# Macaron block on eight cores: feed-forward in plain fp32, sums made on TensorE, norms from PSUM, first chunk of tokens ahead

## The chip, the cores and the metric

The kernel runs on all 8 cores of one Trainium2 chip. Each core takes one of the 8 sequences of 512 tokens with 128 features; the cores exchange nothing. The time is in microseconds of device time, of the slowest core, and lower is better. Cores 0 to 3 are one die, 4 to 7 the other.

## The reference

For each sequence, in fp32:

```
x = x + 0.5 * ffn(layernorm(x))
x = x + attention(layernorm(x))       # with a norm of its own, gamma, beta, 16 causal heads of 64, output bias
x = x + 0.5 * ffn(layernorm(x))

ffn(y)       = (silu(y @ Wg.T) * (y @ Wu.T)) @ Wd.T      # hidden 384; int32 weights times 1/127
attention(y) : q, k, v = y @ Wqkv.T ; softmax(causal(q k.T / 8)) v ; then @ Wout.T + b_out
```

## The kernel before

The 512 tokens are two chunks of 256, each two tiles of 128. The first feed-forward treats chunk 0 and then 1, the second chunk 1 and then 0 (`chunk_of`, L181). A norm (`norm`, L448) is two statistics, two aggregates and a variance on VectorE, a power of -1/2 on GpSimd (`factors`, L239), and a scaling of the two tiles on VectorE (`normed`, L453). TensorE transposes the result into PSUM. ScalarE rounds it to fp32r (`xT_hi`), VectorE makes the rest (`xT_lo`), and every product of gate and up is the sum of two fp32r products (`gate_up`, L631). ScalarE applies silu (`silu`, L309), VectorE multiplies (`hidden`, L468), TensorE forms the down product in plain fp32 (`down`, L646), and VectorE scales it and adds the residual in memory (`ffn_add`, L473).

Attention has 8 pairs of heads with 3 steps each, 24 steps in 12 rounds of two. A step is scores on TensorE, maxima on VectorE, exponentials on ScalarE, a normalisation on GpSimd, transposes on TensorE, and copies on ScalarE and VectorE; after the third, values and output products. Each engine runs a list written out by hand, in order; semaphores join them. Round r takes the scores of steps 2r+2 and 2r+3 and the transposes of steps 2r and 2r+1. Ahead of round 0 stand the projections of pair 0 in plain fp32 (`early_products`, L685), scores of steps 0 and 1, the projections of pair 1 as three fp32r products each (`split_product`, L608), and two of the four products that make the values of the first 8 heads (`early_values`, L692); the third stands in round 0, the fourth in round 1. Later projections lie in the rounds (`PROJECTED`, L141). They need the weights as a high part, made by ScalarE (`qk_weights_hi`, L314), and a low part, by GpSimd (`qk_weights_lo`, L243). ScalarE does its four between the activations of the first feed-forward and in front of attention, GpSimd three of them ahead of attention's norm and one in round 0.

The bias is added to the residual on GpSimd (`add_bias`, L248), each pair's output to it on VectorE (`add_output`, L537), the last two pairs by `add_late` (L543). The tail is the second feed-forward. All loads are issued by SyncE: the two chunks of x, the gate, up and down weights, the vectors, and then attention's weights. `warm` (L618) issues products of zeros, which keep TensorE occupied.

Of the kernel before, what the change touches and what calls it, by code (L numbers as in the profile page):

```python
# [10 lines left out]
P = 128  # L11
SEQ = 512
QT = SEQ // P
CHUNKS = 2
# [22 lines left out]
def build_program(nc):  # L37
# [10 lines left out]
    with ctx:  # L48
# [3 lines left out]
        def sem(name):  # L52
# [18 lines left out]
        wffn = sb("wffn", [P, 2 * HID], FP32R)  # L71
        wdown = sb("wdown", [P, HID])
# [13 lines left out]
        xT_hi = sb("xT_hi", [P, CHUNKS, CT], FP32R)  # L86
        xT_lo = sb("xT_lo", [P, CHUNKS, CT], FP32R)
# [22 lines left out]
        b_c = [[bank[0], bank[1]], [bank[7], bank[2]]]  # L110
        b_gu = [[bank[2], bank[5], bank[6], bank[3], bank[4], bank[7]],
                [bank[6], bank[1], bank[0], bank[3], bank[4], bank[5]]]

        b_last = [bank[1][:, 0:CT], bank[7][:, CT:]]
        b_late = [bank[0][:, 0:CT], bank[6][:, 0:CT]]
# [46 lines left out]
        ffn_weights_ready = sem("ffn_weights_ready")  # L162
# [3 lines left out]
        xT_done, xT_hi_ready, xT_lo_ready = sem("xT_done"), sem("xT_hi_ready"), sem("xT_lo_ready")  # L166
        gate_up_done, silu_ready, hidden_ready = sem("gate_up_done"), sem("silu_ready"), sem("hidden_ready")
        down_done, ffn_added = sem("down_done"), sem("ffn_added")
        xaT_done, xa_ready, xa_hi_ready, xa_lo_ready, bias_added = sem("xaT_done"), sem("xa_ready"), sem("xa_hi_ready"), sem("xa_lo_ready"), sem("bias_added")
        early_done, early_q_ready, early_k_ready, early_v_ready = sem("early_done"), sem("early_q_ready"), sem("early_k_ready"), [sem("early_v_ready0"), sem("early_v_ready1")]  # L170
# [28 lines left out]
        def _(sp):  # L199
# [13 lines left out]
            for c in range(CHUNKS):  # L213
                load_x(c)
            for i in range(3):
                load_ffn(i)
# [8 lines left out]
            for m in (CHUNKS, CHUNKS + 1):  # L225
                sp.wait_ge(ffn_added, m + 1)
                sp.dma_start(chunk(out_d, chunk_of(m)), chunk(xres, chunk_of(m))).then_inc(stored, 16)
# [3 lines left out]
        def _(pool):  # L231
# [11 lines left out]
            def qk_weights_lo(i):  # L243
                pool.wait_ge(wqk_hi_ready, i + 1)
# [3 lines left out]
            def add_bias(c):  # L248

                pool.wait_ge(normed_ready, CHUNKS + c + 1)  # L250
                pool.tensor_tensor(chunk(xres, c), chunk(xres, c), bout[:, :], ALU.add).then_inc(bias_added, 1)
# [3 lines left out]
            factors(1)  # L255
            pool.memset(mask[:, :], 0.0).then_inc(mask_ready, 1)
# [8 lines left out]
            pool.wait_ge(bias_loaded, 16)  # L265
            for c in range(CHUNKS):
                add_bias(c)
# [10 lines left out]
            normalise(0)  # L278
            normalise(1)
            for r in range(ROUNDS - 1):  # L280
                if r == 0:
                    qk_weights_lo(3)
                if r == 1:
# [8 lines left out]
        def _(act):  # L292
# [6 lines left out]
            def weights_hi(i):  # L299
                cols = slice(i * HID, (i + 1) * HID)  # L300
                act.wait_ge(ffn_loaded[i], 16)
                act.activation(wdown[:, :] if i == 2 else wffn[:, cols], wffn_i[:, cols], ACT.Copy).then_inc(ffn_weights_ready, 1)

            def input_hi(m):
                f, c = m // CHUNKS, chunk_of(m)
                act.wait_ge(xT_done, m + 1)
                act.activation(xT_hi[:, c, :], b_c[f][c][:, 0:CT], ACT.Copy).then_inc(xT_hi_ready, 1)
# [10 lines left out]

            weights_hi(0)
            weights_hi(1)  # L320
            input_hi(0)
            weights_hi(2)
            qk_weights_hi(0)
            silu(0, 0)
            input_hi(1)
            silu(0, 1)
            silu(0, 2)
            qk_weights_hi(1)
            silu(1, 0)
            silu(1, 1)  # L330
            qk_weights_hi(2)
            silu(1, 2)
            load_table(ACT.Exp)
            qk_weights_hi(3)
            act.wait_ge(v_loaded[1], 16)
            act.activation(wv_hi[:, :], wv[:, value_cols(1)], ACT.Copy).then_inc(wv_hi_ready, 1)

            def attn_input(c):
                act.wait_ge(xaT_done, c + 1)
                act.activation(chunk(xa_f, c), b_c[0][c][:, 0:CT], ACT.Identity, bias=beta, scale=gamma).then_inc(xa_ready, 1)  # L340

            def early_queries(c):
                act.wait_ge(early_done, 2 * c + 1)
                act.activation(chunk(q_sb[0], c), (b_x, b_t[1])[c][:, 0:CT], ACT.Copy, scale=SM_SCALE).then_inc(early_q_ready, 1)
# [37 lines left out]
            attn_input(0)  # L382
            attn_input(1)
            early_queries(0)
# [3 lines left out]
            act.wait_ge(early_done, 5)  # L388
            act.activation(q_sb[1][:, :], b_x[:, :], ACT.Copy, scale=SM_SCALE).then_inc(early_q_ready, 1)
            exponentials(1, 0)  # L390
            exponentials(1, 1)
            act.wait_ge(early_done, 7)
            act.activation(v_sb[:, 0, 0, :], b_t[1][:, :], ACT.Copy).then_inc(early_v_ready[0], 1)
            for r in range(ROUNDS - 1):
# [20 lines left out]
                if r == 1:  # L415
                    act.wait_ge(early_done, 10)
                    act.activation(v_sb[:, 0, 3, :], b_o[:, :], ACT.Copy).then_inc(early_v_ready[0], 1)
# [7 lines left out]
            for m in (CHUNKS, CHUNKS + 1):  # L425
                input_hi(m)
                for j in range(HJ):
                    silu(m, j)

        @block.vector  # L430
        def _(dve):
            def stats(i):
                c = norm_chunk(i)
                for t in range(TC):
                    last = dve.bn_stats(bnst[:, i, t, :], xres[:, (c * TC + t) * P:(c * TC + t + 1) * P])  # L435
# [17 lines left out]
            def normed(i):  # L453
                c = norm_chunk(i)
                dve.wait_ge(factors_ready, i + 1)
                for t in range(TC):
                    last = dve.tensor_scalar(xn[:, i, t * P:(t + 1) * P], xres[:, (c * TC + t) * P:(c * TC + t + 1) * P],
# [5 lines left out]
            def input_lo(m):  # L463
                f, c = m // CHUNKS, chunk_of(m)
                dve.wait_ge(xT_hi_ready, m + 1)
                dve.tensor_tensor(xT_lo[:, c, :], b_c[f][c][:, 0:CT], xT_hi[:, c, :].bitcast(FP32), ALU.subtract).then_inc(xT_lo_ready, 1)

            def hidden(m, j):  # L468
                f, i = m // CHUNKS, chunk_of(m) * HJ + j
                dve.wait_ge(silu_ready, HJ * m + j + 1)  # L470
                dve.tensor_tensor(h_f[:, i, :], h_f[:, i, :], b_gu[f][i][:, CT:], ALU.mult).then_inc(hidden_ready, 1)  # L471

            def ffn_add(m):  # L473
                f, c = m // CHUNKS, chunk_of(m)
                dve.wait_ge(down_done, m + 1)
                dve.scalar_tensor_tensor(chunk(xres, c), b_c[f][c][:, CT:], FFN_SCALE, chunk(xres, c),
                                         ALU.mult, ALU.add).then_inc(ffn_added, 1)
# [5 lines left out]
            normed(0)  # L483
            input_lo(0)
# [406 lines left out]
```

## Time and profile before

| | us |
|---|---|
| median of 3 runs | 125.93 |
| lowest and highest run | 125.37, 126.4 |
| the profiled execution, its own time | 126.11 |
| its span on the slowest core, core 3 | 124.3 |
| VectorE, ScalarE and GpSimd busy in it | 75.3, 71.1, 46.8 |

The span goes from the first to the last instruction on a core; the execution's own time holds what lies around it too. A busy time is the sum over the instructions of an engine. A matmul of plain fp32 stands in the trace as two records, one of fp32r or bf16 as one. "Idle before" an instruction is the time in which its engine did nothing, with what it waited for.

### The profile page before, as it was taken

To read this page: it belongs to the slowest core of one execution; us is meant where nothing else is said; L and a number is where in the kernel's file an instruction comes from. 1 tells how busy PE (TensorE), PEld (TensorE's weight loads), DVE (VectorE), ACT (ScalarE), POOL (GpSimd) and SP (SyncE) were. 2 spreads that over 40 slices of the span, in tenths; PEclk is the share of its full clock that TensorE was granted. 3 is DMA by queue.
4 is the path that set the end of the run, shared out by engine and by line. 5 is a ranking of instruction groups with operands and counts; after the bars stand their busy time and mean duration, and the time that the engine had idled before them with its cause. 6 is when DMAs were issued, how large, how long until landed. Compare 5 with 4: busy or idle time off the path is not lost.

```text
span 124.3 us, 2461 instructions; the slowest of 8 cores (121.5 to 124.3 us)
## 1 busy us (share of the span) xinstructions
PE 111.8 (90%) x852; PEld 80.9 (65%) x852; DVE 75.3 (61%) x263; ACT 71.1 (57%) x206; POOL 46.8 (38%) x87
## 2 busy tenths in 40 slices
PE   5979668999999999999999999999999988936991
PEld 2349536555737597885669697566868677824990
DVE  0735584687696936629892763987393771248541
ACT  4083954195858892872978195388646393442330
POOL 3523650169195680260349035045707035022000
PEclk9999996899999999999999999999999999999599
DMA  2899500000000000000000000000000000000002
GB/s 86 184 226 256 237 3 0 0 8 0 0 3 0 5 3 0 0 5 0 0 0 0 5 0 0 3 0 8 0 0 0 0 5 0 0 0 0 5 0 84
DMA packets 2316, 3.50 MB, mean 28 GB/s; under 512 B 384, under 2 KB 1408, under 8 KB 2304
## 3 DMA queue, kind: packets, MB, share of 16 engines
q1 hardware_dynamic: 2304, 3.34, 9.6%
q8 instruction: 7, 0.11, 0.4%
q14 instruction: 5, 0.04, 0.1%
HBM read 3.08 MB, written 0.26 MB: 27 GB/s over the span
## 4 chain that ended last, share of the span: by engine, by line
PE 57%; ACT 14%; DVE 13%; DMA 7%; SPq 3%; issue 2%; POOL 1%; ACTq 0%; DVEq 0%
PE bank L758 13%; PE bank L615 11%; PE bank L714 10%; ACT prob L353 8%; DMA wqk<-w_qk 7%; PE bank L781 6%; ACT pt L361 4%; PE bank L653 3%; PE bank L693 3%; DVE bank L517 3%; PE bank L690 3%; PE bank L609 2%; PE bank L611 2%; PE bank L610 2%; DVE bnst L435 2%
## 5 line engine op out<-in xcount | busy, mean ns | idle before, releaser
L275 POOL TENSOR_SCALAR prob<-prob,rrec 128x128 f32<-128x128 f32 (+2 forms) x64 | 32.9, 532 | 43.4 <-DVE rrec L523 43.1
L353 ACT ACTIVATE prob<-bank,negm 128x128 f32<-128x128 f32 (+2 forms) x64 | 33.3, 535 | 19.0 <-DVE negm L517 17.3
L517 DVE CUSTOM_DVE_ANT_0 bank<-bank,mask 128x128 f32<-128x128 f32 (+2 forms) x64 | 29.3, 518 | 0.0
L529 DVE COPY pt<-bank 128x384 f32<-128x384 f32 (+1 forms) x24 | 14.4, 600 | 17.7 <-PE bank L615 17.7
L615 PE MATMUL bank<-ident,prob 128*128 128x128 f32 x160 | 22.0, 276 | 1.1 <-ACT pt L361 1.1
L714 PE MATMUL bank<-k,q 64*128 64x128 f32 (+3 forms) x128 | 21.6, 456 | 0.4
L615 PEld LDWEIGHTS bank<-ident,prob 128*128 128x128 f32 x160 | 18.0, 141 | 4.3 <-ACT pt L361 1.6
L758 PEld LDWEIGHTS bank<-pt,v 128*64 128x64 f32 x288 | 16.1, 137 | 5.1 <-issue 3.1
L758 PE MATMUL bank<-pt,v 128*64 128x128 f32 (+1 forms) x288 | 19.2, 287 | 0.0
L361 ACT ACTIVATE pt<-bank 128x384 f32<-128x384 f32 (+1 forms) x24 | 12.9, 536 | 7.0 <-PE bank L615 7.0
L714 PEld LDWEIGHTS bank<-k,q 64*128 64x128 f32 x128 | 9.7, 186 | 8.5 <-issue 3.4
L353 ACT ACTIVATION_READ_ACCUMULATOR prob<-bank,negm 128x1 f32 x64 | 13.6, 212 | 0.0
L523 DVE RECIPROCAL rrec<-rsum 128x2 f32<-128x2 f32 (+1 forms) x24 | 4.0, 168 | 9.4 <-ACT prob L353 9.4
L781 PE MATMUL bank<-wo,o 128*128 128x128 f32 x64 | 8.9, 282 | 0.2 <-ACT o L375 0.2
L653 PE MATMUL bank<-wdown,h_f 128*128 128x128 f32 x48 | 8.0, 318 | 1.1 <-DVE h_f L471 1.1
L517 DVE DVE_READ_ACCUMULATOR2_ANT negm<- 128x1 f32 x64 | 8.9, 140 | 0.0
L781 PEld LDWEIGHTS bank<-wo,o 128*128 128x128 f32 x64 | 7.9, 191 | 1.5 <-ACT o L375 1.2
L471 DVE TENSOR_TENSOR h_f<-h_f,bank 128x256 f32<-128x256 f32 x12 | 5.0, 421 | 6.5 <-ACT h_f L312 6.2
L241 POOL TENSOR_TENSOR rstd<-vareps,minus_half 128x2 f32<-128x2 f32 x6 | 4.2, 701 | 12.3 <-DVE vareps L446 12.2
L653 PEld LDWEIGHTS bank<-wdown,h_f 128*128 128x128 f32 x48 | 7.3, 226 | 1.6 <-DVE h_f L471 1.5
L620 PE MATMUL bank<-zero_bf 128*128 128x512 bf16 x18 | 6.6, 524 | 1.3 <-POOL zero_bf L233 1.3
L609 PE MATMUL bank<-xa_lo,wqk_hi 128*128 128x512 f32 x14 | 7.4, 528 | 0.3
(70 smaller groups left out, 129.4 us busy)
## 6 DMA issues: line engine op xcount, KB each, us to landing
wqk<-w_qk SPq DMA_DIRECT2D x4, 256.0 KB, 8.3
wffn_i<-w_ffn SPq DMA_DIRECT2D x3, 192.0 KB, 5.0
wv<-w_v SPq DMA_DIRECT2D x2, 256.0 KB, 7.7
wo<-w_o SPq DMA_DIRECT2D x1, 512.0 KB, 6.8
xres<-x SPq DMA_DIRECT2D x2, 128.0 KB, 2.7
out<-xres SPq DMA_DIRECT2D x2, 128.0 KB, 1.7
bout<-b_out SPq DMA_DIRECT2D x1, 128.0 KB, 8.4
vec<-vectors SPq DMA_DIRECT2D x1, 1.0 KB, 4.8
```

The costliest lines, as they stand in the source:

```text
L275: last = pool.tensor_scalar(cols, cols, stat(rrec, s, i, h), 1.0, ALU.mult, ALU.mult)
L353: last = act.activation(prob[h][:, s % PROBS, cols], b_s[s % 2][h][:, cols], ACT.Exp, bias=stat(negm, s, i, h), scale=-1.0, accum_out=stat ...
L361: act.activation(pt[0][:, s % PTS, 0:cols_of(s)], b_t[0][:, 0:cols_of(s)], ACT.Copy).then_inc(pt_ready[0], 1)
L517: last = dve.tensor_tensor_reduce(tile, tile, mask[:, SEQ - P * (q + 1):], scale=-1.0, scalar=-MASKED, op0=ALU.add, op1=ALU.min, accum_out ...
L529: dve.tensor_copy(pt[1][:, s % PTS, 0:cols_of(s)], b_t[1][:, 0:cols_of(s)]).then_inc(pt_ready[1], 1)
L609: pe.matmul(dst, lhs[0], rhs[1], start=start, stop=False)
L615: last = pe.transpose(dst[:, t * P:(t + 1) * P], src[:, t * P:(t + 1) * P], ident[:, :])
L620: pe.matmul(into[:, :], zero_bf[:, 0:P], zero_bf[:, :], start=True, stop=True)
L653: last = pe.matmul(b_c[f][c][:, CT + t * P:CT + (t + 1) * P], h_f[:, i, t * P:(t + 1) * P], wdown[:, j * P:(j + 1) * P], start=(j, t) == ( ...
L714: last = pe.matmul(b_s[s % 2][h][:, block_cols(s, i)], q_sb[n % 2][half(h), q * P:(q + 1) * P], k_sb[n % 2][half(h), 0:(q + 1) * P], start ...
L758: last = pe.matmul(into[half(h), dst], v_sb[:, g, kt, head * DH:(head + 1) * DH], pt[h][:, s % PTS, src], start=start and kt == 0, stop=st ...
L781: last = pe.matmul(into[:, t * P:(t + 1) * P], o_sb[n % 2][:, q * P:(q + 1) * P], wo[:, n, :], start=start and t == 0, stop=stop and t == ...
```

## The change

- The feed-forward's inputs are copied once, in fp32 (`input_copy`), and gate and up are plain fp32 products; for a chunk the three gates come first, then the three ups. The weights are fp32: ScalarE converts gate, VectorE up, GpSimd down.
- The residual enters PSUM as a product with the identity (`residual`), at the second feed-forward with the bias as a second one; the down products, and in the tail the last outputs, are added there. The 0.5 and the weights' scales are applied in `hidden`.
- The second and third norm read that sum in PSUM; ScalarE copies it to memory (`copy_sum`).
- x and weights are loaded in the order x0, gate, x1, up, down.
- Chunk 0 goes ahead: its norm of attention, transposes, first projections and scores of step 0 are issued before chunk 1's. Three of the value products stand ahead of round 0, the fourth in round 0.
- The conversions of the query, key and second value weights move behind the exponential table's load: ahead of round 0, and into rounds 0, 1, 3 and 4. GpSimd makes both parts of group 0.
- In the tail, 8 and 2 warming products stand around the transposes; elsewhere some are dropped.

```
             for c in range(CHUNKS):
-                load_x(c)
-            for i in range(3):
-                load_ffn(i)
+            load_x(0); load_ffn(0); load_x(1); load_ffn(1); load_ffn(2)      (five lines)
 GpSimd
             factors(0)
             factors(1)
+            pool.wait_ge(normed_ready, 2)
+            pool.wait_ge(ffn_loaded[2], 16)
+            pool.tensor_copy(wffn[:, 2 * HID:], wffn_i[:, 2 * HID:]).then_inc(down_weights_ready, 1)
...
-            for i in range(3):
-                qk_weights_lo(i)
+            pool.tensor_copy(wqk_hi[:, group_cols(0)], wqk[:, group_cols(0)]).then_inc(first_wqk_hi_ready, 1)
+            qk_weights_lo(0)
...
             normalise(0)
+            qk_weights_lo(1)
             normalise(1)
             for r in range(ROUNDS - 1):
+                if r in (1, 4):
+                    qk_weights_lo({1: 2, 4: 3}[r])
 ScalarE
+            act.activation(wffn[:, 0:HID], wffn_i[:, 0:HID], ACT.Copy).then_inc(gate_weights_ready, 1)
+            input_copy(0)
             silu(0, 0)
             silu(0, 1)
+            input_copy(1)
             silu(0, 2)
+            for j in range(HJ):
+                silu(1, j)
             load_table(ACT.Exp)
...
             attn_input(0)
+            copy_sum(0, 0)
+            early_queries(0)
             attn_input(1)
+            copy_sum(0, 1)
             early_queries(1)
             exponentials(0, 0)
             exponentials(0, 1)
+            (copy of value tile 0)
+            qk_weights_hi(1)
+            exponentials(1, 0)
             (copy of the queries of pair 1)
             exponentials(1, 1)
+            (copy of value tile 1; wv_hi)
 VectorE
             norm(0, FFN_EPS)
+            normed(0)
             norm(1, FFN_EPS)
+            dve.tensor_copy(wffn[:, HID:2 * HID], wffn_i[:, HID:2 * HID]).then_inc(up_weights_ready, 1)
             normed(1)
             for j in range(HJ):
+                hidden(0, j)
+            dve.wait_ge(sum_done, 1)
             norm(a, ATTN_EPS)
+            hidden(1, 0)
+            hidden(1, 1)
+            normed(a)
+            hidden(1, 2)
+            dve.wait_ge(sum_done, 2)
             norm(b, ATTN_EPS)
             normed(b)
+            early_keys(0)
+            maxima(0, 0)
+            maxima(0, 1)
+            early_keys(1)
+            attn_split(0)
+            attn_split(1)
+            maxima(1, 0)
+            maxima(1, 1)
 TensorE, first feed-forward
+            gates(0, 0, 1, 2)
+            residual(0, 0)
+            ups(0, 0, 1, 2)
             ffn_input(1)
             down(0, 0)
+            gates(1, 0, 1, 2)
+            residual(0, 1)
             down(0, 1)
             down(0, 2)
+            ups(1, 0, 1, 2)
             down(1, 0)
             down(1, 1)
 TensorE, start of attention
             attn_input(0)
+            down(1, 2)
+            warm(2, b_s[1][1])
             early_products(0)
+            warm(1, b_s[1][1])
             scores(0)
+            early_values(0, b_o).then_inc(early_v_done, 1)
+            attn_input(1)
             early_products(1)
             scores(1)
             (six split products of pair 1)
             (two value products)
 TensorE, tail
             pe.wait_ge(o_ready, LAST)
+            residual(1, 1)
+            residual(1, 0)
             outputs(LAST - 1, 1, b_sum[1][1])
...
             outputs(LAST, 0, b_sum[1][0], stop=True).then_inc(out_done, 1)
+            warm(8, bank[3])
             ffn_input(a)
+            warm(2, bank[3])
+            gates(a, 0, 1, 2)
+            ups(a, 0, 1, 2)
             ffn_input(b)
             down(a, 0)
+            gates(b, 0, 1, 2)
             down(a, 1)
+            ups(b, 0, 1, 2)
             down(a, 2)
             for j in range(HJ):
                 down(b, j)

+            def residual(f, c):
+                pe.matmul(b_sum[f][c], ident[:, :], chunk(xres, c), start=True, stop=False)
+                if f == 1:
+                    pe.matmul(b_sum[f][c], ident[:, :], bout[:, :], start=False, stop=False)
```

## Rows read from the trace of the kernel before

**Rows 1.** The page, busy time and share of the span by engine.

```profile
PE 111.8 (90%) x852; PEld 80.9 (65%) x852; DVE 75.3 (61%) x263; ACT 71.1 (57%) x206; POOL 46.8 (38%) x87
```

**Rows 2.** Spans and granted clock by core.

```profile
core 0: 121.5 us, clock 0.986
...
core 3: 124.3 us, clock 0.973
```

**Rows 3.** Chain of waits of core 3 (start, us, what).

```profile
4.46 8.21 DMA wqk<-w_qk
...
19.84 3.30 PE bank L690 x8
...
28.18 1.50 PE bank L714 x12
```

**Rows 4.** Chain of waits of core 0.

```profile
18.61 1.79 PE bank L690 x8
...
23.72 1.72 PE bank L693 x4
25.44 1.50 PE bank L714 x12
```

**Rows 5.** Windows: stretch, us, busy by engine, clock, DMA; core 3, last core 2.

```profile
17.30:19.50 2.20, 0.66 (x4) 0.40 (x4) 1.54 (x8) 0.57 (x1) 0.72 (x1) 0.99 0.00 0
19.50:23.10 3.60, 3.60 (x12) 2.53 (x10) 1.13 (x3) 1.33 (x3) 0.00 (x0) 0.53 0.00 0
...
110.00:112.30 2.30, 0.00 (x0) 0.00 (x0) 1.41 (x8) 0.24 (x2) 0.70 (x1) 1.00 0.00 0
...
115.30:118.30 3.00, 3.00 (x16) 3.00 (x16) 1.35 (x4) 0.88 (x3) 0.00 (x0) 0.50 0.00 0
...
19.00:21.00 2.00, 2.00 (x6) 1.56 (x5) 0.42 (x1) 0.64 (x2) 0.00 (x0) 0.50 0.00 0
```

**Rows 6.** Timeline of core 3, first feed-forward (start, us, instruction, idle before).

```profile
5.23 0.60 DVE L457 TENSOR_SCALAR xn<-xres,bnmv,rstd 128x128 f32<-128x128 f32 x2
...
6.61 0.94 ACT L302 ACTIVATE wffn<-wffn_i 128x384 fp32r<-128x384 int32 x2 [4.38 <-DMA wffn_i<-w_ffn]
7.45 0.36 ACT L307 ACTIVATE xT_hi<-bank 128x256 fp32r<-128x256 f32 x1
...
9.59 0.40 PE L639 MATMUL bank<-xT_hi,wffn 128*128 128x256 f32 x2
...
9.83 0.40 PE L643 MATMUL bank<-xT_lo,wffn 128*128 128x256 f32 x2
...
14.68 1.28 ACT L294 ACT_TABLE_LOAD   x1
```

**Rows 7.** Groups by line and shape (count, busy us, mean ns, idle before).

```profile
L246 POOL TENSOR_TENSOR wqk_lo<-wqk,wqk_hi 128x512 fp32r<-128x512 f32 x4 | 5.1, 1280 | 5.2 <-ACT wqk_hi L317 5.2
L471 DVE TENSOR_TENSOR h_f<-h_f,bank 128x256 f32<-128x256 f32 x12 | 5.0, 421 | 6.5 <-ACT h_f L312 6.2
```

**Rows 8.** Timeline of core 0, scores of steps 0 and 1.

```profile
20.33 1.81 PE L714 MATMUL bank<-k,q 64*128 64x128 f32 x12
```

**Rows 9.** Timeline of core 3, the tail.

```profile
106.78 1.53 PE L758 MATMUL bank<-pt,v 128*64 128x128 f32 x20
...
108.23 1.60 PE L781 MATMUL bank<-wo,o 128*128 128x128 f32 x12
...
109.43 0.42 DVE L545 TENSOR_TENSOR xres<-bank,xres 128x256 f32<-128x256 f32 x1 [2.36 <-PE bank L781]
109.89 0.49 DVE L435 BATCH_NORM_STATS2 bnst<-xres 128x6 f32<-128x128 f32 x2
...
110.95 0.70 POOL L241 TENSOR_TENSOR rstd<-vareps,minus_half 128x2 f32<-128x2 f32 x1 [6.38 <-DVE vareps L446]
...
113.25 0.50 PE L639 MATMUL bank<-xT_hi,wffn 128*128 128x256 f32 x2 [0.47 <-ACT xT_hi L307]
...
121.75 0.42 DVE L476 SCALAR_TENSOR_TENSOR xres<-bank,xres 128x256 f32<-128x256 f32 x1 [0.47 <-PE bank L653]
```

More of the change, by code:

```diff
@@ L211, in load_v @@
                 sp.dma_start(wv[:, value_cols(g)], wv_d[:, value_cols(g)]).then_inc(v_loaded[g], 16)
[L213 to L216 removed]
+            load_x(0)
+            load_ffn(0)
+            load_x(1)
+            load_ffn(1)
+            load_ffn(2)
             sp.dma_start(vec[:, :], vec_d).then_inc(vectors_loaded, 16)
@@ L424, in _, with normed_tile @@
             load_table(ACT.Silu)
[L425 to L428, printed above, removed]
+            a, b = CHUNKS, CHUNKS + 1
+            act.wait_ge(stats_ready, 2 * CHUNKS + 1)
+            copy_sum(1, 1)
+            act.wait_ge(stats_ready, 2 * CHUNKS + 2)
+            copy_sum(1, 0)
+            input_copy(a)
+            silu(a, 0)
+            input_copy(b)
+            silu(a, 1)
+            silu(a, 2)
+            for j in range(HJ):
+                silu(b, j)
         @block.vector
         def _(dve):
+            def normed_tile(i, t):
+                c = norm_chunk(i)
+                return (chunk(xres, c), b_sum[0][c], b_sum[1][c])[i // CHUNKS][:, t * P:(t + 1) * P]
             def stats(i):
-                c = norm_chunk(i)
                 for t in range(TC):
-                    last = dve.bn_stats(bnst[:, i, t, :], xres[:, (c * TC + t) * P:(c * TC + t + 1) * P])
+                    last = dve.bn_stats(bnst[:, i, t, :], normed_tile(i, t))
                 last.then_inc(stats_ready, 1)
@@ L587, in _ @@
             copy_probs(STEPS - 1)
-            add_late(1)
-            dve.wait_ge(out_added, LAST)
-            a, b = 2 * CHUNKS, 2 * CHUNKS + 1
-            norm(a, FFN_EPS)
-            normed(a)
-            add_late(0)
-            dve.wait_ge(out_added, LAST + 1)
-            norm(b, FFN_EPS)
-            input_lo(CHUNKS)
-            normed(b)
-            for j in range(HJ):
-                hidden(CHUNKS, j)
-            input_lo(CHUNKS + 1)
-            for j in range(HJ):
-                hidden(CHUNKS + 1, j)
-            for m in (CHUNKS, CHUNKS + 1):
-                ffn_add(m)
+            na, nb = 2 * CHUNKS, 2 * CHUNKS + 1
+            dve.wait_ge(out_done, LAST)
+            norm(na, FFN_EPS)
+            dve.wait_ge(out_done, LAST + 1)
+            stats(nb)
+            dve.wait_ge(second_sum_copied, 1)
+            normed(na)
+            moments(nb)
+            variances(nb, FFN_EPS)
+            dve.wait_ge(second_sum_copied, 2)
+            normed(nb)
+            a, b = CHUNKS, CHUNKS + 1
+            for m in (a, b):
+                for j in range(HJ):
+                    hidden(m, j)
+            for m in (a, b):
+                c = chunk_of(m)
+                dve.wait_ge(sum_done, m + 1)
+                dve.tensor_tensor(chunk(xres, c), b_down[1][c], chunk(xres, c), ALU.add).then_inc(out_ready, 1)
         @block.tensor
@@ L629, in ffn_w, with gates, ups @@
                 return wffn[:, cols]
[L631 removed]
+            def gates(m, *js):
                 f, c = m // CHUNKS, chunk_of(m)
[L633 to L644 removed]
+                for j in js:
+                    if j == 0:
+                        pe.wait_ge(xT_ready, m + 1)
+                        if m == 0:
+                            pe.wait_ge(gate_weights_ready, 1)
+                    pe.matmul(b_gu[f][c * HJ + j][:, 0:CT], ffn_w(0, j), xT[:, c, :], start=True, stop=False)
+            def ups(m, *js):
+                f, c = m // CHUNKS, chunk_of(m)
+                if m == 0:
+                    pe.wait_ge(up_weights_ready, 1)
+                for j in js:
+                    pe.matmul(b_gu[f][c * HJ + j][:, CT:], ffn_w(1, j), xT[:, c, :], start=False, stop=True).then_inc(gate_up_done, 1)
             def down(m, j):
@@ L688, in early_products @@
                     pe.wait_ge(qk_loaded[0], 16)
-                for i, into in enumerate(((b_x, b_o), (b_t[1], b_t[0]))[c]):
-                    pe.matmul(into[:, 0:CT], wqk[:, unit_cols(0, i)], chunk(xa_f, c), start=True, stop=True).then_inc(early_done, 1)
+                for i, (into, done) in enumerate(((b_q0, early_q_done), (b_k0, early_k_done))):
+                    pe.matmul(chunk(into, c), wqk[:, unit_cols(0, i)], chunk(xa_f, c), start=True, stop=True).then_inc(done, 1)
             def early_values(kt, into):
@@ L776, in pair_values, with outputs @@
                 last.then_inc(pv_done, 1)
-            def outputs(n, c, into, start, stop):
+            def outputs(n, c, into, start=False, stop=False):
                 for t in range(TC):
```

240 lines of the change are left out of this document (86 added, 154 removed).

## The prediction

> **What bounds the kernel now.** I read the page's shares first: TensorE is busy for 90% of the span [rows 1], so work added to it counts unless it falls into a gap. Then the cores: the slowest, core 3, has 124.3 us, the fastest 121.5 us, with 0.973 and 0.986 of the clock granted [rows 2]. The chains of waits of the two say where 2.8 us come from. On core 3 the chain hangs on the load of the second group of query and key weights until 12.67 us, since ScalarE converts it ahead of the activations of the second chunk [rows 3]; then the eight records of the first fp32 projections take 3.30 us. On core 0 they take 1.79 us, and the first scores of the main rounds start at 25.44 us against 28.18 [rows 3, 4]. The windows give the reason for the second part: 0.53 of the clock granted on core 3 at 19.5 to 23.1 us, after a stretch with TensorE busy for 0.66 of 2.2 us; core 2 fell too, the other six did not [rows 5]. From there to the end the two cores run the same work, 2.74 us apart at the start and 2.8 at the end. The same windows show half clock once more in the tail, at 115.3 to 118.3 us.
>
> So three stretches matter: the first feed-forward up to the first scores of round 0; the rounds, where TensorE hardly rests; and the tail from the last output products. I sum for the slowest core, against its execution's own time of 126.11 us (span 124.3 and 1.8 around it), which lies 0.2 us above the median of 125.93.
>
> **The first feed-forward.** Plain fp32 replaces two fp32r products. The eight records [rows 4] are four products of 256 columns, 1.79 us, so one costs 0.43 to 0.45; one of the four fp32r ones costs 0.12 (the L639 and L643 rows start 0.24 apart, two products each [rows 6]). A chunk goes from 12 x 0.12 = 1.4 us to 6 x 0.43 = 2.6 us, and each residual sum adds 0.43. Gone are the hi/lo split, a ScalarE copy and a VectorE subtraction with a wait between them, and the conversions of all other weights ahead of the activations. The transposed input was copied at 7.45 because ScalarE had to convert two weight groups after 6.61 [rows 6]; now it needs one. The first weights are issued 0.47 us sooner, second rather than third; I take 6.3 for landing, 0.5 for the conversion, 0.4 for the copy, and gates start at 7.25 (7.87 before). The input's second half is now issued 0.47 later; its norm starts only behind the first one's scaling (5.23 + 0.60), which hides that unless it lands after 8.5. VectorE's conversion of the up weights and GpSimd's of the down weights end before 9.5 even if GpSimd needs the 1.28 us of a two-input subtraction of 512 columns [rows 7]; they are needed at 9.0 and 10.5. Without that cover they would cost what they are late.
>
> From 7.25, with TensorE in its written order: three gates, the residual, three ups 3.0 us; transposes 0.2; ScalarE's copy of the second input and its latencies 0.7 (11.15). Then gates and residual 1.7, two blocks of down 0.9: first sum ready at 13.95. Norm of it, two statistics, two aggregates and one variance, 1.0 as between 109.89 and 110.95, and GpSimd's power 0.75 with its start [rows 9]; VectorE does two hidden products of 0.42 [rows 7] meanwhile, scaling 0.6, third hidden product 0.42, last down and its drain 0.65: the second sum is ready at 17.6. The load of the exponential table, 1.28 us [rows 6], is moved on ScalarE behind the last activation and ends at 17.1, ahead of the first attention input: hidden.
>
> **Up to round 0.** Here the change adds a wait. VectorE takes the second norm (1.0), waits for GpSimd (0.8) and scales (0.6) ahead of the copy of the first keys: 20.05, keys 20.5. The first scores wait for them; ScalarE, ready, waits behind TensorE. Scores of step 0 take 0.75 of the 1.81 us of both steps [rows 8], the value product moved ahead 0.86 (two of them, four records, took 1.72 [rows 4]), transposes with drain 0.45, ScalarE's input 0.6, the query and key products 1.1, the key copy 0.42, two splits into hi and lo 1.35, six fp32r products of 512 columns, at the rate above, 1.4, and two value products 1.7. That ends at 29.2: TensorE's own work after 16.5 is only some 8.7 us of it, and it stands idle for 3.8. Against 28.18 this is **+1.0**. For core 0, without the late load and the half clock, it would be +3.5. Copying both sums back to fp32 memory on ScalarE (0.38 each) lies under TensorE's products.
>
> **The rounds.** One value product fewer (round 1's, now ahead of round 0), 0.86, and the scores of step 3 no longer wait 0.1 for exponentials: **-0.95**. The conversions moved into rounds (ScalarE 0.6 each; GpSimd's 1.28 each, one of them between the first two normalisations) fall where those engines wait: GpSimd is busy 38%, ScalarE 57% [rows 1]. Uncovered, they would cost up to 1.3. The bias additions on GpSimd vanish, off the path.
>
> **The tail.** Two identity products per chunk, 4 x 0.43 = 1.72 us, stand behind the last probability transposes and before values and outputs that followed without a gap (106.78 and 108.23 [rows 9]); nothing hides them. The final sum is then read in PSUM, so the addition of 0.42 at 109.43 goes, 0.46 with its start: the statistics begin 1.26 later, gates at 114.57 instead of 113.25 (+1.32). Six products 2.6, transposes and one down 0.65, the second input's copy, three gates 1.3, a down 0.44, three ups 1.3, the last activation and product 0.85, last down 0.65, add 0.42: end at 123.2 against 121.75 + 0.42 = 122.17. The plain products' longer stream is paid for by full clock: eight warming products of 0.21 fill the wait for the norm, where TensorE had stood still from 109.8 to 112.3 and half clock for 3.0 us had cost 1.5 [rows 5]. **+1.1**. Statistics and scaling from PSUM are not in the trace; scaling two tiles of 128 columns from memory takes 0.60 [rows 6], the product of 256 with one side in PSUM 0.42 [rows 7], so I take nothing and keep +0.4 for three on the path and -0.1 in the range.
> The Trainium skill, "VectorE: DVE Perf Modes", "Why PSUM operands drop a tier", says that an fp32 operand in PSUM costs the double rate that a one-input operation has from SBUF; no scaling from PSUM is in this trace to compare. An estimate from it is 64 cycles at the page's 0.96 GHz, 0.07 us a tile, 0.13 a norm, which would make the sum 0.4 larger.
>
> Sum: +1.0 - 0.95 + 1.1 = +1.15 on 126.11: **127.3 us**, 1.1% above the median.
>
> **The rivals.** (1) *Half clock in the start.* Between 18.9 and 26 TensorE would have gaps of about 1.4, 0.8, 0.7 and 0.5 us. Before, it was busy for 0.66 of 2.2 us and two of eight cores fell; one core that falls sets the time. For it: more idle time in all. Against: no gap as long, and single warming products. Three microseconds at half clock, with some gaps inside, cost 1.3: 128.6. Chance 0.27.
> (2) *The start is bound by TensorE's work, not by copies* (the other side). If the other engines run ahead of it, the 3.8 us of gaps close; the place is the key copy behind the second norm. It decides in favour of the change when round 0's scores start before 26.6 us. With three quarters closed: 127.3 - 2.8 = 124.5. For it: one load off the path, and half the chunk's attention can start early. Against: VectorE's order is fixed and the norm stands before the keys. Chance 0.18.
> (3) *The tail stays at half clock* in spite of the warming products: 3 us of it, +1.5, 128.8. Chance 0.10.
> (4) My forecast, 0.45, own range 126.3 to 128.2.
>
> One per cent (1.26 us: 124.67 and 127.19) is about what a measurement of this kernel can tell from no change. Slower by more: half of the forecast's 0.45 and a bit, nearly all of (1) and (3): 0.55. Faster: 0.12 from (2) and little else: 0.15. Within: 0.30. The range takes (2) at 124.5 and (1) with +0.6 of unknown terms: 124.5 to 129.2.
>
> **What would show it.** Gates at 7.0 to 7.4 us and the cores closer together (under 1.5 us apart if no clock falls): the start is right. The key copy behind the second scaling near 20, gaps of TensorE adding to over 3 us before 26, round 0's scores at 29 to 29.3. The four tail residual records together about 1.7 us, statistics near 111, clock at 1.00 after 112. Wrong would be: scores before 26.6, plain products off 0.43, an engine other than TensorE late in rounds 0, 1 or 4.

## The result and the profile after

| | before | after |
|---|---|---|
| median, us | 125.91 | 128.71 |
| lowest and highest run | 125.37, 126.4 | 128.65, 128.8 |
| profiled execution, its own time | 126.11 | 128.71 |
| its span, slowest core | 124.3 (core 3) | 126.9 (core 5) |

The ratio is 1.0225, its 95% interval 1.0173 to 1.0277: 2.8 us slower, where 1.4 were forecast. The sign was right and 128.71 lies inside the whole range, but outside the forecast's own one (126.3 to 128.2), and the effect is twice what I said. Every time below leaves out the executions in which one die ran clearly slower than the other or that were over 1.5% above the fastest of their kernel, of which one reached 141 us. No rival occurred: every core has the full clock, round 0 starts late, and the tail runs at full clock.

Shares by engine on the page of after, and then its cores, which answer to [rows 1, 2]:

```profile
PE 117.2 (92%) x856; PEld 84.1 (66%) x856; DVE 73.3 (58%) x256; ACT 71.0 (56%) x207; POOL 46.4 (37%) x87
```
```profile
core 0: 126.4 us, clock 1.000
...
core 5: 126.9 us, clock 1.000
```

Before, the cores lay 2.8 us apart and the slowest had a late load and half clock in the start; now they are 0.5 us apart. So a disturbed slowest core of before is compared with eight cores of after that all have the full clock, and still the change loses. Windows over three stretches, cut where round 0's scores start, where the last probability transposes start, and where the last addition ends (us, busy with number of instructions for TensorE, its weight loads, VectorE, ScalarE and GpSimd, then the granted clock, DMA share and GB/s). After, core 5:

```profile
16.50:29.83 13.33, 10.29 (x44) 5.60 (x43) 7.67 (x30) 8.27 (x25) 2.49 (x6) 1.00 0.01 2
29.83:106.40 76.57, 74.53 (x637) 54.54 (x637) 51.63 (x177) 50.72 (x157) 36.11 (x64) 1.00 0.01 1
106.40:124.77 18.37, 17.35 (x112) 13.84 (x112) 7.19 (x24) 6.27 (x15) 1.39 (x2) 1.00 0.01 4
```

Before, core 3, the same three stretches:

```profile
16.50:28.11 11.61, 10.05 (x39) 5.72 (x38) 7.67 (x30) 5.78 (x18) 3.96 (x7) 0.85 0.01 2
28.11:105.45 77.34, 75.31 (x639) 54.94 (x639) 51.56 (x178) 50.58 (x158) 34.30 (x64) 1.00 0.01 1
105.45:122.17 16.72, 13.04 (x94) 11.51 (x94) 8.65 (x28) 5.82 (x13) 1.39 (x2) 0.90 0.00 1
```

The difference of spans falls into the three terms of the prediction: the start **+1.72** (29.83 against 28.11), the rounds **-0.77** (76.57 against 77.34), the tail **+1.65** (18.37 against 16.72). Together 2.60, which is 126.9 less 124.3. In the rounds TensorE's busy time fell by 0.78 and its idle time stayed (2.04 against 2.03): a product less, and nothing uncovered. In the tail it went from 3.7 us of idle time to 1.0 and was busy for 4.3 us more, of which the ten warming products are about 2.1 and the identity products 1.7. In the start it idles for 3.0 us, though it has the full clock.

The chain of waits of after between the second sum and round 0's scores (start, us, what) shows which waits those are; it answers to [rows 3, 4]:

```profile
17.66 0.51 DVE bnst L452 x2
...
19.45 0.73 DVE xn L473 x2
20.18 0.34 DVE k L514
20.52 0.14 issue
20.66 0.93 PE bank L718 x8
21.58 1.05 PE bank L697 x2
...
22.89 0.58 ACT xa_f L334
23.47 0.04 issue
23.52 1.15 PE bank L694 x4
...
24.68 0.42 DVE k L514
...
26.44 0.14 issue
...
29.90 1.28 PE bank L718 x9
```

The second norm stands whole on this chain, ahead of the copy of keys that belong to the first chunk and had been ready for over a microsecond. The timeline of the same core gives the idle time of TensorE behind it (last bracket):

```profile
20.66 0.93 PE L718 MATMUL bank<-k,q 64*128 64x128 f32 x8 [1.52 <-DVE k L514]
...
23.52 1.13 PE L694 MATMUL bank<-xa_f,wqk 128*128 128x256 f32 x4 [0.66 <-ACT xa_f L334]
...
25.25 1.13 PE L718 MATMUL bank<-k,q 64*128 64x512 f32 x4 [0.61 <-DVE k L514]
```

The chain of after in the tail, which answers to [rows 9]:

```profile
107.35 0.43 PE bank L631 x2
...
108.65 0.43 PE bank L633 x2
...
112.11 0.51 DVE bnst L452 x2
...
115.67 1.56 PE bank L646 x6
117.24 1.29 PE bank L653 x6
...
119.31 1.48 PE bank L646 x6
...
122.53 1.80 PE bank L662 x16
```

The four identity products (L631 the residual, L633 the bias) take 0.43 each on an unbroken TensorE chain: 1.73 us, with nothing beside them. Behind 122.53 stand sixteen records of down products in a row.

### The profile page after: what moved, and what is told of

The parts are those of the page before. It is cut to its first block, busy times and chain, and to the rows that moved or that the text cites. A ratio compares the mean times of both kernels' runs of the same rounds, so it can differ in the third digit from the quotient of the medians.

```text
span 126.9 us, 2468 instructions; the slowest of 8 cores (126.4 to 126.9 us)
## 1 busy us (share of the span) xinstructions
PE 117.2 (92%) x856; PEld 84.1 (66%) x856; DVE 73.3 (58%) x256; ACT 71.0 (56%) x207; POOL 46.4 (37%) x87
## 4 chain that ended last, share of the span: by engine, by line
PE 67%; DVE 13%; ACT 13%; issue 2%; POOL 2%; DVEq 0%; ACTq 0%; POOLq 0%
PE bank L762 13%; PE bank L618 11%; PE bank L718 9%; ACT prob L350 8%; PE bank L785 6%; PE bank L646 5%; PE bank L623 5%; PE bank L662 4%; ACT pt L358 3%; PE bank L653 3%; PE bank L697 3%; DVE bank L521 3%; PE bank L612 2%; PE bank L614 2%; PE bank L613 2%
## 5 line engine op out<-in xcount | busy, mean ns | idle before, releaser
L533 DVE COPY pt<-bank 128x384 f32<-128x384 f32 (+1 forms) x24 | 14.4, 601 | 17.0 <-PE bank L618 17.0
L623 PE MATMUL bank<-zero_bf 128*128 128x512 bf16 x26 | 9.0, 489 | 1.3 <-POOL zero_bf L239 1.3
L314 ACT ACTIVATE h_f<-bank 128x256 f32<-128x256 f32 x12 | 4.5, 385 | 9.9 <-PE bank L653 9.7
L482 DVE SCALAR_TENSOR_TENSOR h_f<-h_f,bank 128x256 f32<-128x256 f32 x12 | 4.9, 419 | 7.2 <-ACT h_f L314 7.1
L662 PE MATMUL bank<-wffn,h_f 128*128 128x128 f32 x48 | 6.9, 283 | 0.1
```

Source lines behind the costliest of these rows:

```text
L533: dve.tensor_copy(pt[1][:, s % PTS, 0:cols_of(s)], b_t[1][:, 0:cols_of(s)]).then_inc(pt_ready[1], 1)
L623: pe.matmul(into[:, :], zero_bf[:, 0:P], zero_bf[:, :], start=True, stop=True)
L662: last = pe.matmul(b_down[f][c][:, t * P:(t + 1) * P], h_f[:, i, t * P:(t + 1) * P], ffn_w(2, j), start=f == 1 and (j, t) == (0, 0), stop= ...
```

## The experiments

The theory: the loss is (a) the wait for the second norm ahead of the first keys, (b) the second chunk's transposes queued behind a value product, (c) the identity products in the tail, (d) plain fp32 for gate and up; and the warming products alone, which the change also brings, gain. The rival: TensorE is the bound in the start, so that closing a wait there only moves it; and the sums are hidden by the waits of the norm.

**e1: keys ahead of the second scaling.** On VectorE alone:

```
             norm(b, ATTN_EPS)
-            normed(b)
...
             early_keys(0)
+            normed(b)
             dve.wait_ge(mask_ready, 2)
```

> The changed kernel with one move: VectorE copies the first keys before it scales the second chunk, while GpSimd still works on the factors. Theory (the start is a chain of copies, and the first scores wait for a key copy that stands behind the scaling): the scores of step 0 start at 19.5 us instead of 20.66, all that follows is 1.0 to 1.2 us sooner, 127.6 us. Rival (the start is bound by TensorE's own work, its gaps close by themselves): the scores start sooner but round 0 does not, 128.6.

Measured: 127.57 us (127.5 to 127.6). Timeline of e1, core 6:

```profile
19.59 0.93 PE L718 MATMUL bank<-k,q 64*128 64x128 f32 x8 [0.39 <-DVE k L513]
...
28.78 1.57 PE L718 MATMUL bank<-k,q 64*128 64x384 f32 x12
```

The first scores start 1.07 earlier, round 0's 1.05, and the time falls by 1.14. TensorE's wait shrank from 1.52 to 0.39 and was not refilled elsewhere: the chain decides, not TensorE's work.

**e2: also the transposes of chunk 1 ahead of the value product.** e1, and on TensorE:

```
             scores(0)
+            attn_input(1)
             pe.wait_ge(v_loaded[0], 16)
             pe.wait_ge(first_sum_copied, 1)
             early_values(0, b_o).then_inc(early_v_done, 1)
-            attn_input(1)
```

> The same, and the transposes of the second chunk stand ahead of the first value product, which then covers ScalarE's copy of the second attention input. Theory: another 0.7 us, the wait of 0.66 us before the second chunk's projections and part of the value product's 0.86; 126.9 us, round 0's first scores at 27.9 us instead of 29.83. Rival: no more than the first move gave, since the transposes then wait for the scaling.

Measured: 126.72 us (126.66 to 127.12), 1.99 under after. Timeline of e2, core 1:

```profile
20.66 1.02 PE L697 MATMUL bank<-wv,xa_f 128*128 128x512 f32 x2
...
21.52 1.09 PE L694 MATMUL bank<-xa_f,wqk 128*128 128x256 f32 x4
...
27.81 1.57 PE L718 MATMUL bank<-k,q 64*128 64x384 f32 x12
```

The value product now covers ScalarE's copy of the second input (0.66 us of idle time of TensorE in after); the projections follow it without a gap. Round 0 starts 2.02 earlier than in after, two moved calls in all.

**e3: no identity products in the tail.** Both `residual(1, *)` are dropped and the first outputs start the sum; residual and bias of the last feed-forward are left out of it, nothing takes their place.

```
-            residual(1, 1)
-            residual(1, 0)
-            outputs(LAST - 1, 1, b_sum[1][1])
+            outputs(LAST - 1, 1, b_sum[1][1], start=True)
...
-            outputs(LAST - 1, 0, b_sum[1][0])
+            outputs(LAST - 1, 0, b_sum[1][0], start=True)
```

> The changed kernel without the four identity products of the tail, so the last residual and the bias are left out of the result (the last copy of the sum then holds the output products of two pairs alone). Theory (they stand uncovered on the path): 1.73 us less, 127.0 us. Rival (the last probability copies or the last outputs' copies would be waited for in their place): 0.5 less or nothing.

Measured: 126.98 us (126.9 to 126.99), 1.73 under after. Timeline of e3, core 7:

```profile
110.38 0.49 DVE L452 BATCH_NORM_STATS2 bnst<-bank 128x6 f32<-128x128 f32 x2 [2.36 <-PE bank L785]
```

The statistics start 1.73 sooner than the 112.11 of after, the whole length of the four products.

**e4: no warming in the tail.** Both calls dropped:

```
-            warm(8, bank[3])
             ffn_input(a)
-            warm(2, bank[3])
```

> The changed kernel without the 8 and 2 products of zeros in the tail. Theory (they keep the clock and cost nothing): the granted clock falls to one half for about 3 us after 115 us in the tail on all cores, as before the change, and the time is 1.3 to 1.6 us longer, 130.1 us. The two products between transposes and gates could cost up to 0.1 us, which then is won. Rival (the gaps are short enough without them): clock 1.00 and 128.6.

Measured: 130.7 us (130.38 to 131.15), 2.0 over after. Cores of e4, then windows of core 7 (columns as above):

```profile
core 0: 126.2 us, clock 1.000
...
core 7: 128.6 us, clock 0.987
```
```profile
114.00:116.00 2.00, 0.75 (x3) 0.50 (x4) 1.09 (x6) 0.38 (x1) 0.69 (x1) 1.00 0.00 0
116.00:118.00 2.00, 2.00 (x8) 1.59 (x7) 0.69 (x2) 0.00 (x0) 0.00 (x0) 0.65 0.04 8
118.00:120.00 2.00, 2.00 (x6) 1.53 (x5) 0.42 (x1) 0.38 (x1) 0.00 (x0) 0.50 0.00 0
```

Six of the eight cores fell to 0.50, the lower level of 1.2 GHz, where I had expected all eight: cores 2, 5 and 7 at 116.1 to 116.5, shortly after TensorE took up the gates, cores 1, 3 and 6 at 114.1 to 114.9, at the transposes or between them and the gates. Cores 0 and 4 did not fall. Their gates begin within 0.2 us of those of cores 1, 3 and 6, and they are 1.3 to 1.8 us shorter; they had run the same instructions, so why those two kept the clock is open. The price is 2.0 by the medians and 1.7 by the slowest spans (128.6 against 126.9), where I had 1.5 from [rows 5]. The three gates and three ups take 4.4 us on core 7 and 2.7 on core 0, which is 1.7 of it.

**e5: gate and up in one fp32r product.** The weights and the copied inputs are declared fp32r, down stays fp32; the low part of the input is left out of the product.

```
-        wffn = sb("wffn", [P, WJ * P])
+        wffn = sb("wffn", [P, 2 * HID], FP32R)
+        wdown = sb("wdown", [P, HID])
...
-        xT = sb("xT", [P, CHUNKS, CT])
+        xT = sb("xT", [P, CHUNKS, CT], FP32R)
```

> The changed kernel with gate and up as one fp32r product each instead of plain fp32 (the input and these weights are rounded to fp32r, the low part is left out of the result). Theory (the plain products stand on the path in all four chunks): 24 products of 0.43 become 24 of 0.12, 7.4 us of TensorE's work; with the waits for ScalarE and VectorE that then show (silu and hidden of the last product, the conversion of the up weights) about 5 us less, 123.7 us. Rival (the copies bind the start and the tail anyhow): 2 us less or under. Terms as forecast: 0.43 for each.

Measured: 124.1 us (10 runs, 123.83 to 125.0), ratio to before 0.9879 (0.9841 to 0.9917). 24 products of 0.43 became 24 of 0.12, 7.4 us of TensorE work, and 4.6 us of time; the rest falls into waits that TensorE's work had covered, above all for VectorE's hidden products, which follow the activations: 2.7 us on core 3 of this run, none in after. This is one fp32r product, not the two of the kernel before, so it does not measure what plain fp32 costs against before.

**e6: the kernel before with the warming products alone.**

```
             a, b = CHUNKS, CHUNKS + 1
+            warm(8, b_s[1][1])
             ffn_input(a)
+            warm(2, b_s[1][1])
```

> The kernel before with the changed kernel's 8 and 2 products of zeros in the tail. Theory (full clock in the tail is worth 1.5 us to whichever kernel has it): clock 1.00 after 112 us, 1.3 us less at least, 124.6 us, for the low part's waits leave little room. Rival (clock or not, the tail waits for VectorE and ScalarE): within 0.4 us of before.

Measured: 123.71 us (123.42 to 124.39), ratio 0.9885 (0.9822 to 0.9948), a gain of 1.45 by the ratio, with an interval from 0.65 to 2.2. The median of all core spans falls by 2.0, from 122.85 to 120.85. Windows of e6, core 6:

```profile
115.30:118.30 3.00, 3.00 (x26) 2.82 (x24) 1.53 (x5) 1.15 (x3) 0.00 (x0) 1.00 0.00 0
```

The clock of 0.50 at 115.3 to 118.3 of [rows 5] is gone; ten products of zeros are all that was added.

**e7: the kernel before with the weight conversions at the places of after.** Query, key and value parts leave the first feed-forward and GpSimd's queue ahead of attention's norm, and go into rounds 0, 1, 3 and 4 (short form):

```
             silu(0, 2)
-            qk_weights_hi(1)
             silu(1, 0)
             silu(1, 1)
-            qk_weights_hi(2)
             silu(1, 2)
             load_table(ACT.Exp)
-            qk_weights_hi(3)
-            (wait for wv; wv_hi)
+            qk_weights_hi(1)
+            qk_weights_hi(2)
...
-            for i in range(3):
-                qk_weights_lo(i)
+            qk_weights_lo(0)
```

> The kernel before with the changed kernel's places for the conversions of the later query, key and value weights: behind the first feed-forward's activations and in rounds. Theory (the load of the second weight group sets the slowest core's start): the cores' spans come within 1 us of each other where no clock falls, and the slowest core has 1.1 us less, 124.8 us. Where half clock falls at the start it stays, 1.7 us. Rival (the conversions in the rounds cost what the start wins): within 0.3 us of before.

Measured: 125.18 us (124.21 to 125.99), ratio 0.9956 (0.9892 to 1.0019): not resolved from nothing, and less than expected. But the time is that of the slowest of eight cores. The median of all core spans is 121.55 against 122.85 of the kernel before beside it, so a typical core gains 1.3 us. Cores of e7:

```profile
core 5: 123.8 us, clock 0.972
core 6: 120.6 us, clock 0.984
```

The load of query and key weights is on neither chain, yet core 5 is 3.2 us longer. The start of its chain has another load, that of the gate weights; then the fp32 down product at half speed:

```profile
2.09 6.30 DMA wffn_i<-w_ffn
...
12.00 0.85 PE bank L654 x4
```

Gates begin at 9.26 there and at 7.3 to 8.7 on the other seven, and core 5 alone has half clock in the first feed-forward, from 11 to 14.4 us; the tail lost clock on all eight. So the late conversions take one load off the path, while another transfer and the clock still set the slowest core. Round 0's scores start at 24.7 to 25.6 us on the seven other cores and at 27.74 on core 5. In the kernel before they start at 25.4 to 26.3 on the six that keep the clock in the start, and the loads of these weights reach further there than the prediction has it: it took core 0 for a core without the late load, but that core's chain hangs on the load of the next group until 12.62 us, and seven of the eight chains hang on such a load. Chain of before, core 0:

```profile
4.95 7.67 DMA wqk<-w_qk
```

So the +3.5 for core 0 was not for a core without the load (and 29.2 less 25.44 is 3.8). How often a core meets a start like that of core 5 isn't known.

**e8: the tail's scalings read the copy in memory.** PSUM or memory, all else alike:

```
-                    last = dve.tensor_scalar(xn[:, i, t * P:(t + 1) * P], normed_tile(i, t),
+                    src = (tile t of xres) if i >= 2 * CHUNKS else normed_tile(i, t)
+                    last = dve.tensor_scalar(xn[:, i, t * P:(t + 1) * P], src,
```

> The changed kernel with the tail's two scalings reading ScalarE's copy of the sum in memory instead of PSUM; the statistics still read PSUM. Theory (a scaling of two tiles takes 0.73 from PSUM and 0.60 from memory, and chunk 1's stands on the path): 0.13 us less, 128.6 us. Rival (it is the place in the chain, not the source): no difference, 128.7.

Measured: 128.65 us against 128.71, not resolved as a time, and the slowest span is 126.9 in both. But the trace resolves the scaling itself. The two forms in after, and then e8's timeline, core 5:

```profile
L473 DVE TENSOR_SCALAR xn<-bank,bnmv,rstd x8: 402/406/411, 15.8 to 116.3; 128x128 f32<-128x128 f32 x8
L473 DVE TENSOR_SCALAR xn<-xres,bnmv,rstd x4: 341/344/346, 4.7 to 7.3; 128x128 f32<-128x128 f32 x4
```
```profile
113.94 0.60 DVE L474 TENSOR_SCALAR xn<-xres,bnmv,rstd 128x128 f32<-128x128 f32 x2 [0.50 <-ACT xres L337]
...
124.19 0.42 DVE L608 TENSOR_TENSOR xres<-bank,xres 128x256 f32<-128x256 f32 x1 [0.61 <-PE bank L663]
```

A pair takes 0.60 rather than 0.73; gates and the last addition come 0.16 earlier than in after (115.67 and 124.35), 0.04 of it already at the statistics (112.07 against 112.11).

**e9b: the tail's sums as before.** Bias added on GpSimd early, the residual on VectorE at the end, the norm from memory; the start of after is kept.

```
+                pool.tensor_tensor(chunk(xres, c), chunk(xres, c), bout[:, :], ALU.add).then_inc(bias_added, 1)
...
+                dve.wait_ge(out_done, (LAST + 1, LAST)[c])
+                dve.tensor_tensor(chunk(xres, c), b_sum[1][c], chunk(xres, c), ALU.add).then_inc(out_added, 1)
...
-            residual(1, 1)
-            residual(1, 0)
```

> The changed kernel with the tail's sums as before the change: no identity products, GpSimd adds the bias after the first sum's copy, VectorE adds the last outputs (0.42 each) and the third norm reads memory. Theory: the 1.73 us of identity products go, 0.46 us of the addition comes back, the scaling from memory gives 0.1: 127.3 us. Rival (that run without any sum lost less than it showed since the copy by ScalarE went on): 127.8 or more.

Measured: 127.19 us (127.15 to 127.27), 1.52 under after. Of the 1.73 of e3, an addition of 0.42 on VectorE comes back, and the norm from memory saves 0.13: 1.44 worked out.

**e9: e9b and the two moves of e2.**

> The same with the key copy ahead of the scaling and the second chunk's transposes ahead of the first value product. Theory (start and tail add up, since the rounds carry a shift through unchanged): 2.0 us under that, 125.3 us. Rival (GpSimd's bias additions now collide with the earlier normalisations): 126 or more.

Measured: 125.2 us (10 runs, 124.91 to 125.34), ratio 0.9962 (0.9935 to 0.9988). The parts add: 1.99 and 1.52 make the 3.51 measured.

**e10: the kernel before with e6 and e7 together.** The arithmetic of before, unchanged.

> The kernel before with the warming products in the tail and the later places of the weight conversions. Theory (tail and start add up): 0.3 to 1.1 us under the kernel before with warming products alone, 123.2 us, with half clock at the start on some cores and spans that differ by the 1.7 us it costs. Rival: no difference to warming alone, 124.05.

Measured: 122.24 us (121.78 to 122.26), ratio 0.9714 (0.9654 to 0.9774). Chain of e10, core 7:

```profile
18.40 1.79 PE bank L691 x8
...
25.23 1.50 PE bank L715 x12
```

The spans of all eight cores lie within 0.5 us (119.5 to 120.0) with 0.997 or more of the clock, in the start too, and their gates all begin between 7.4 and 8.2. The product of the two ratios alone would be 0.984; the pair does better. By the median of all core spans there is no such surplus: 122.85 in the kernel before, 120.85 with the warming products (-2.0), 121.55 with the late conversions (-1.3), 119.95 with both (-2.9, or -2.75 against the 122.7 of before beside it). The surplus is one of the slowest core: taking one cause away shows little while another still holds one core back. In the four runs none of 32 cores had less than 0.997 of the clock, and in e6 one of 24 did, so that the late conversions keep the clock up in the start isn't shown.

Set beside e9, which also has the full clock on every core, e10 shows what is left of the loss once the start's order and the tail's sums are mended. Round 0's scores start at 27.89 us in e9 (core 2) and at 25.16 in e10 (core 7), +2.73; the rounds take 76.45 against 77.32, -0.87; the tail 16.91 against 15.19, +1.72. In both tails the gates start 7.80 us behind the last probability transposes, so the 1.72 stand wholly behind them. The stretch from the gates to the end of the last addition, e9 and then e10:

```profile
112.14:121.25 9.11, 8.64 (x50) 7.59 (x50) 3.80 (x10) 2.47 (x7) 0.68 (x1) 1.00 0.02 7
```
```profile
110.28:117.67 7.39, 6.68 (x50) 6.11 (x50) 4.82 (x15) 2.58 (x7) 0.69 (x1) 1.00 0.00 1
```

TensorE is busy for 1.96 us more there. That is plain fp32 together with its order of gates and ups, against two fp32r products; no run changes the precision alone.

**e11: e9 with the one-pass product of e5.** The low part is left out as there.

> All that helped, in one kernel: the changed kernel with keys and transposes moved, the tail's sums on VectorE and GpSimd, and one fp32r product for each of gate and up (the low parts are left out of the result). Theory (the gains add up): 124.1 less 2.0 less 1.3, 120.8 us; faster than both. Rival (with TensorE less loaded the clock falls at the start or in the tail on the slowest core): 122 to 122.5, with a granted clock of 0.97 to 0.99 on it.

Measured: 120.66 us (7 runs, 120.54 to 121.19), ratio 0.9596 (0.9546 to 0.9645), 8.05 under after; 1.99, 1.52 and 4.61 make 8.12. The fastest of all, with less precise gates; e10 is the fastest with the arithmetic of before.

## Why the prediction was right in sign and wrong in size

**The first feed-forward** came near the times worked out: gates at 7.11 (7.25), the first sum at 14.02 (13.95), the second at 17.66 (17.6), the keys copied at 20.52 (20.5). At the gates that is luck. I had them wait for the weights, landing at 6.3 and converted by 6.8. On core 5 ScalarE converts them at 3.68, and on all eight cores they are done by 5.5. The gates wait for the input's copy, and that for the transposes. Their input is ready at 5.29, but on core 5 they stand in TensorE's queue behind the eleven products of zeros at its start. ScalarE and then the chain of core 5, and TensorE's timeline of core 0:

```profile
3.68 0.52 ACT L322 ACTIVATE wffn<-wffn_i 128x384 f32<-128x384 int32 x1 [1.46 <-DMA wffn_i<-w_ffn]
```
```profile
1.34 4.88 PE bank L623 x11
```
```profile
1.34 3.84 PE L623 MATMUL bank<-zero_bf 128*128 128x512 bf16 x11 [1.34 <-POOL zero_bf L239]
```

On core 0 the gates start at 6.57 and the span is 126.4, on core 5 at 7.11 and 126.9; on all eight the span less the start of the gates is the same to 0.15 us. So the cores differ by their start alone, and beside core 0 the slowest one loses about 0.5 us there. No run has fewer of these products. Why the same eleven take 3.84 to 4.88 us, with 1.00 of the clock granted in the rows, is open.

From the gates to the first sum it was 0.2 more than I had, since the first three products behind a wait take 1.56 rather than 1.3. From there to the copied keys it was 6.50 rather than 6.55, though two scalings from PSUM, which I had taken at nothing, are 0.13 longer each; other steps were shorter by as much.

**Up to round 0** is the first term of the wrong size: +1.0 forecast, +1.72 measured. The mechanism is the one named, and e1 and e2 take it away. What failed is the sum behind 20.5: the forecast's 8.7 us, to 29.2, are 9.4 on the chain, from 20.52 to 29.90. I added durations from rows in which the products follow one another, and let each instruction start as its input ended. On the chain of after, products that come first behind a wait take longer: the scores 0.93 rather than 0.75, the value product 1.05 to the transposes rather than 0.86, and the first split product 0.47 rather than 0.23, together 0.6. Each change of engine costs something too: 0.14 twice between VectorE's result and the product on it, 0.02 to 0.04 elsewhere, together 0.4, of which my sum held a part. The transposes, which I had at 0.45, give 0.2 back. This is read from the trace; no run isolates it. TensorE's idle time from 16.5 on is 3.0 us rather than 3.8, where the three warming products, about 0.6, count as busy, which I had left out.

The handovers are also in the kernel before, but there TensorE's own work covered them: in the chain of e10 the stretch from the second norm's transposes to round 0's scores is TensorE alone, 7.3 us without one "issue". A chain that moves between TensorE and other engines needs both terms; one on TensorE alone doesn't.

**The rounds** are the second: -0.95 forecast, -0.77 measured. TensorE's busy time fell by 0.78 with the value product gone, and the 0.1 of waiting I expected to go stayed: the idle time is the same to 0.01. The conversions moved into the rounds cost nothing, as said; their cover held.

**The tail** is the third: +1.1 forecast, +1.65 measured. Counted from the last transposes, statistics stand where I had them (the 1.26 for identity products less an addition is right, and e3 gives the 1.73). Then gates +0.15: 0.13 of it the scaling from PSUM, by e8's trace. The first three products behind a wait take 1.56 rather than 1.3, twice, +0.26 each time; the copy of the second input, 0.42 in my sum, is nearly hidden, -0.37. And the end: I had the last activation, the last product and the last down block, 1.50, behind the last up. But TensorE has four down blocks queued there, and they need 1.80 whatever the activations do: +0.32 with the drain. Together 0.62, on 1.03 before rounding. Here a chain of latencies was summed where the queue of one engine was longer.

**Scaling from PSUM.** The measured surplus is 62 ns for a tile of 128 columns (406 against 344) and 0.13 us for a norm. The Trainium skill, "VectorE: DVE Perf Modes", section "Why PSUM operands drop a tier", says that an operand in PSUM holds an fp32 operation at the single rate. The estimate worked out from that in the prediction was 0.07 for a tile and 0.13 for a norm, and the trace agrees. I had gone by the nearest row instead, the hidden product of 0.42 with one side in PSUM [rows 7]; but that has two inputs, and the scaling one. Its +0.4 for three norms would have made the sum 127.7: nearer, and still too low by 1.0.

**The rivals.** Half clock in the start (0.27) didn't come: 1.000 on all cores over 6 us with gaps of 1.52, 0.66 and 0.61. That TensorE's work binds the start (0.18) falls by the 29.83 and by e1, where closing a gap gave its full length. Half clock in the tail in spite of the warming (0.10) falls too; without it the clock drops (e4). The forecast's own range was too narrow upward: neither the longer first products nor the changes of engine were in its ends.

**What stays open.** Why a core keeps or loses its clock in the start of the kernel before: the same program shows 0.50 on some cores and 1.00 on others. Why a first product behind a wait takes longer. What plain fp32 costs by itself against the two fp32r products, which no run isolates. And what fewer products of zeros at the very start would give.

## What to carry to other kernels

When work moves off the engine that bounds the kernel onto a chain through several engines, price each change of engine (here 0.02 to 0.14 us) and the first product behind each wait (here about 0.2 us more), and check at each end what the bound engine has queued: the later of the two counts. A copy queued behind a norm that it doesn't need costs the whole norm; look for that order first, since moving one call gave 1.1 us. Try the parts of a change that only keep the clock up on the old kernel alone, for here they hid a loss: warming and later conversions on the kernel before give 122.24 us, the whole change 128.71.

## What the runs showed of the hardware

Ten products of zeros in the tail decide between 1.00 and 0.50 of the clock for the 3 to 4 us behind them: worth 1.45 us of the slowest core in the kernel before (e6; 2.0 of the median core) and 2.0 in the changed one (e4). In e4's profile two cores kept the full clock where six with the same instructions lost it; over its four runs 4 of 32 did. And in the changed kernel TensorE is busy for 92% of the span on all eight cores at once, with 1.000 of the clock granted on every one. In after's trace a VectorE scaling of 128 fp32 columns takes 341 to 346 ns from memory and 402 to 411 ns from PSUM.
